# Fused GNN block on one core: sums of the attention stage loaded one group ahead, its softmax in six parts, small work moved between engines and stages

## The chip, the cores and the metric

The kernel runs on one core of one Trainium2 chip. The metric is the device time of one execution in microseconds (us).

## The reference, cut to what matters

Four graph layers follow one another, each as `x = x + layer(relu(layernorm(x)))`, over 100000 nodes with 128 features. They share 25000 edges (src, dst), sorted by dst. The second layer is the attention, which the change is about:

```python
x = leaky(x, 0.01) @ W1.T + b1
h = (x @ Wg.T).reshape(N, H, C)                  # H = 4 heads
alpha = leaky(a_src[src] + a_dst[dst], 0.2)
amax = segment_max(alpha, dst)
ex = exp(alpha - amax[dst])
coeff = ex / (segment_sum(ex, dst)[dst] + 1e-16)
out = segment_sum(h[src] * coeff[:, :, None], dst).reshape(N, H * C) + bias_g
out = leaky(out, 0.01) @ W2.T + b2
```

The third layer is a hypergraph convolution on the same edges, with a bias b (`L2_gnn_b`, the kernel's constant K2); the fourth is a tensor product over the edges.

## The kernel before, in words

The edges lie in 196 tiles of 128, in 49 groups of 4 tiles (NG = 49). Six stages run one after the other, and at the end of each all engines meet (`stage_end`). Stage 3 is the attention ("GAT" and "GATSUM"), stage 4 the first half of the hypergraph layer ("HYP").

Each engine has its own program. In stage 3 each is an unrolled loop `for s in range(SLOTS)`; one pass is called a slot here, and SLOTS = NG + SUMS_AFTER + 1. In slot s, with k = s - SUMS_AFTER for the group whose sum is made (SUMS_AFTER = 20):

- **POOL** (L797 to L806) gathers the source and the target rows of a group from the node table with eight indirect DMAs (L803), up to four groups ahead, by `GAT["taken"]`. It is not bound to slots.
- **DVE** (L2233): `attend(s)` (L2068) subtracts constants from the gathered rows (L2074, L2076, L2077), copies four columns of each row away (L2078, L2079), makes the layernorm's statistics (L1937, L1927) and, once ACT has the square roots (L1353), its scales (L1945, L1946). Then `product(k)` (L2210) multiplies the loaded h by the coefficients that PE has spread, `chain_products(k-1)` (L2225) sums along the sorted edges with a scan, and `leaky(k-2)` (L2230) finishes the activation.
- **PE** (L1074): `spread(k)` (L1061), the answers to softmax steps (L1028, L1033, L1037, L1055), `delta(k-3)` (L1069), `turn(s)` (eight transposes, L1012), `project(s-1)` (L1022 to L1024).
- **ACT** (L1471): roots and normalisation of group s (L1353, L1360), `rows_on(s-1)` (L1422), `keep(s-2)` (L1413, L1415), the softmax part's loads, exps and stores, `biased(k-1)` (L1461), `keep_sums(k-4)` (L1467, and its DMA, L1469).
- **SP** (L636): `store(s-2)` of logits and h (L632, L634), each after ACT's keep of the same slot; then `load_for_sums(k)` (L512): coefficients (L519), h (L523, named gat_h), flags (L524). It waits, for the first group of a part, for the stored coefficients, and for the spread and the scan of three groups earlier (a ring of SRING = 3).

The softmax is done in parts, CHUNKS, of 12 or 13 groups. For a part that ends before group b, the logits come back from DRAM with 64 edges a lane (`load_lanes`, slot b+2). Then 12 steps `soften(c, n)` (L2122) run in slots b+3 to b+6, three a slot (L84), between DVE's other work; most end in a question that PE answers. The coefficients are stored in slot b+6 (L1449). ACT loads its exp table for the exps (L1438, L1444) and then the sqrt table again (L1353).

In stage 4 (L2271) `front(G)` adds the attention's result to the rows kept in `big` (L2274) and makes statistics; then the group before is scanned (L1951), and `scale(G)` follows. POOL gathers four tiles a group (L730). Two further stages follow.

Of the kernel before, what the change touches and what calls it, by code (L numbers as in the profile page):

```python
# [27 lines left out]
H, C = 4, 32  # L28
# [38 lines left out]
CHUNKS = [(0, 13), (13, 25), (25, 37), (37, 49)]  # L67
SUMS_AFTER = 20
WIDEST = 104
# [117 lines left out]
def build_gnn(nc, x, src, dst, edge_attr_4, edge_attr_8, edge_weight, node_vec1, node_vec1_n2,  # L187
# [22 lines left out]
    with ctx:  # L210
# [10 lines left out]
        work = sb("work", [P, 15360])  # L221
# [82 lines left out]
        rows_c, run_c = work[0:H, 15020:15020 + 2 * WIDEST], work[0:H, 15230:15230 + WIDEST + 2]  # L304
        kept_max = [work[0:H, 15340 + k:15341 + k] for k in range(2)]
        kept_sum = [work[0:H, 15342 + k:15343 + k] for k in range(2)]
        drop, start_sum, scale_c = (work[0:H, 15344 + k:15345 + k] for k in range(3))
        scale_all, first_in = work[:, 15347:15348], work[:, 15348:15349]
        assert max(lanes_of(c) for c in range(len(CHUNKS))) <= WIDEST

# [51 lines left out]
        GAT = loop_sems("gat", "var dev taken norm h hT hTs al hh kept logits")  # L362
# [165 lines left out]
        def _(sp):  # L528
# [107 lines left out]
            for s in range(SLOTS):  # L636
                if 2 <= s < NG + 2:
                    store(group(s - 2))
                if 0 <= s - SUMS_AFTER < NG:
                    load_for_sums(sp, group(s - SUMS_AFTER))  # L640
# [51 lines left out]
        def _(pool):  # L692
# [104 lines left out]
            def body(G):  # L797
                if G.from_(UNROLL):
                    pool.wait_ge(GAT["taken"], G.g - (UNROLL - 1))
                for of, to in ((idx["src_d"], big[:, G.g * GROUP * ROW:(G.g + 1) * GROUP * ROW]), (idx["dst_d"], rows_r[G.place])):  # L800
                    for t in range(GROUP):
                        at_ = G.g * GROUP + t
                        g_.indirect_dma_start(to[:, t * ROW:(t + 1) * ROW], None, table,  # L803
                                              bass.IndirectOffsetOnAxis(ap=of[:, at_:at_ + 1], axis=0)
                                              ).then_inc(rows_in.of(G), 16)
# [34 lines left out]
        def _(pe):  # L840
# [185 lines left out]
            def lanes_to_rows(L):  # L1026
                asked_next()
                T.transpose(bank[7][0:H, 0:L], ends_c[0:L, :], ident[0:L, 0:L])  # L1028
                T.transpose(bank[7][0:H, WIDEST:WIDEST + L], endz_c[0:L, :], ident[0:L, 0:L]).then_inc(answered, 1)

# [187 lines left out]
        def _(act):  # L1218
# [189 lines left out]

            def keep(G):
                act.wait_ge(GAT["al"], G.g + 1)  # L1410
                if G.from_(2):
                    h_stored.wait(act, "GAT", G.before(2))
                S_.activation(lg_r[G.slot][0:H, :], bank[3][0:H, :], ACT.Identity, bias=cols[0:H, 4:5]).then_inc(GAT["logits"], 1)  # L1413
                act.wait_ge(GAT["hh"], G.g + 1)
                S_.activation(hst_r[G.slot], bank[2][:, :], ACT.Identity, bias=cols[:, 3:4]).then_inc(GAT["kept"], 1)  # L1415
# [55 lines left out]
            for s in range(SLOTS):  # L1471
                k = s - SUMS_AFTER
                if s < NG:
                    G = group(s)
                    deviations(G, GAT, W8)
                    norm(G, GAT, lambda t: v8[G.slot][:, t * P:(t + 1) * P], v8[G.slot], W8, small[G.slot])
# [4 lines left out]
                for c, (_, b) in enumerate(CHUNKS):  # L1481
# [4 lines left out]
                    if s == b + 6:  # L1486
                        store_coefficients(c)
                if 0 <= k - 1 < NG:
                    biased(group(k - 1))
                if 0 <= k - 4 < NG:  # L1490
                    keep_sums(group(k - 4))
# [86 lines left out]
        def _(dve):  # L1578
# [489 lines left out]
            def attend(G):  # L2068
                rows_in.wait(dve, "GAT", G)
                if G.from_(2):  # L2070
# [4 lines left out]
                need(order.off)  # L2075
                done(V.tensor_tensor(rs[:, :, 0:D], rs[:, :, 0:D], over(wts["K2"][:, :], GROUP), ALU.subtract))  # L2076
                done(V.tensor_tensor(t4(v8[G.slot])[:, GROUP:W8], rd[:, :, 0:D], over(wts["K1"][:, :], GROUP), ALU.subtract))  # L2077
                done(V.tensor_copy(cols4(sc_s, G, 16).rearrange("p (t c) -> p t c", c=4), rs[:, :, D:ROW]))  # L2078
                V.tensor_copy(cols4(sc_d, G, 16).rearrange("p (t c) -> p t c", c=4), rd[:, :, D:ROW]  # L2079
                              ).then_inc(GAT["taken"], 1)  # L2080
                need(order.off)
                statistics(G, GAT, lambda t: v8[G.slot][:, t * P:(t + 1) * P], W8)
                scales(G, GAT, W8)
# [9 lines left out]
            def run_row(L, op1, op0, initial, forward):  # L2093

                link(V.tensor_copy(rows_c[:, 0:WIDEST + L], bank[7][0:H, 0:WIDEST + L]))
                if forward:
                    ask(V.tensor_tensor_scan(run_c[:, 1:L + 1], rows_c[:, WIDEST:WIDEST + L], rows_c[:, 0:L], initial, op0, op1))
                else:
                    ask(V.tensor_tensor_scan(run_c[:, L - 1::-1], rows_c[:, WIDEST + L - 1:WIDEST - 1:-1], rows_c[:, L - 1::-1], initial, op0, op1))
# [133 lines left out]
            for s in range(SLOTS):  # L2233
                k = s - SUMS_AFTER
                if s < NG:
                    attend(group(s))
                steps = steps_at(s)
# [6 lines left out]
                if 0 <= k - 1 < NG:  # L2244
                    chain_products(group(k - 1))
# [7 lines left out]
            assert SLOTS - SUMS_AFTER - 1 == NG  # L2253
            s4 = sc_s[:, :].rearrange("p (t c) -> p t c", c=4)
# [16 lines left out]
            def front(G):  # L2271
                rows_in.wait(dve, "HYP", G)
                r = cols4(big, G, GROUP * ROW).rearrange("p (t c) -> p t c", c=ROW)[:, :, 0:D]
                V.tensor_tensor(r, r, t4(in_r[G.place]), ALU.add).then_inc(HYP["taken"], 1)  # L2274
# [169 lines left out]
```

## Time and profile before

| | us |
|---|---|
| median of 3 runs | 3442.6 (3440.16 to 3443.26) |
| profiled execution, its own time | 3443.02 |
| its span in the profile | 3441.2 |
| busy in the span: PE, DVE | 1724.7, 1917.5 |
| busy in the span: ACT, POOL | 1098.5, 2314.4 |

Busy time is a sum over six stages with different limits: POOL, the busiest engine, is busy for 67% of the span. The chip moved 437.26 MB, 127 GB/s over the span. The mean granted clock of TensorE is 0.674 of full speed.

### The profile page before, as it was taken

The numbers are of one execution on the slowest core, as the hardware profiler recorded it, in microseconds if no ns is written. First come the engines' busy times: TensorE is split into PE (matmuls) and PEld (weight loads), VectorE is DVE, ScalarE is ACT, GpSimd is POOL, SyncE is SP. The second block draws the span as 40 slices with busy tenths as digits, with TensorE's granted clock in tenths as the row PEclk, the third lists the DMA queues.
The fourth block names the chain that finished last, engine by engine and source line by source line (L and its number), as shares of the span: only waits on it lengthen the run. The fifth ranks groups of instructions, "written<-read, shape, count | busy, mean of one in ns | idle before, by whom it ended". The sixth has DMA issues, their size and how long they took to land.

```text
span 3441.2 us, 37840 instructions
## 1 busy us (share of the span) xinstructions
PE 1724.7 (50%) x7833; PEld 1286.0 (37%) x7833; DVE 1917.5 (56%) x6452; ACT 1098.5 (32%) x2977; POOL 2314.4 (67%) x1989
## 2 busy tenths in 40 slices
PE   1441008887425533343345333667777646555553
PEld 1441006777302212111123233445555535445543
DVE  7974448878524634434436577533333338666664
ACT  1321006765325533333332455322222222221220
POOL 4776877888877753343200577688888878888887
PEclk9655558989757866666665555666666658666676
DMA  8999993556522332222224355556555546555554
GB/s 186 259 314 361 338 338 78 62 62 113 67 53 79 83 81 76 66 82 76 59 70 130 100 131 130 115 110 117 114 113 112 117 110 139 113 116 110 117 112 75
DMA packets 429398, 437.26 MB, mean 127 GB/s; under 512 B 63107, under 2 KB 354798, under 8 KB 428976
## 3 DMA queue, kind: packets, MB, share of 16 engines
q0 software_dynamic: 128576, 130.98, 23.8%
q1 hardware_dynamic: 237472, 240.03, 22.8%
q10 hardware_dynamic: 63251, 65.24, 6.7%
q14 instruction: 76, 0.62, 0.1%
q8 instruction: 23, 0.38, 0.0%
HBM read 248.75 MB, written 187.31 MB: 127 GB/s over the span
## 4 chain that ended last, share of the span: by engine, by line
POOL 51%; issue 18%; DVE 10%; DMA 8%; ACT 7%; PE 5%; ACTq 1%; SPq 1%; DVEq 0%; POOLq 0%
POOL out_dram L744 25%; POOL work L730 11%; POOL big L730 6%; DMA work<-gat_h 4%; ACT work L1360 4%; POOL big L776 3%; POOL work L776 3%; POOL big L803 2%; POOL work L803 2%; DVE work L1937 2%; PE bank L1069 1%; PE bank L953 1%; DVE work L2225 1%; DMA out_dram<-big,idx_add_s 1%; ACT work L1422 1%
## 5 line engine op out<-in xcount | busy, mean ns | idle before, releaser
L1951 DVE TENSOR_TENSOR_SCAN work<-work,bank 128x512 f32<-128x512 bf16 (+1 forms) x294 | 364.1, 1264 | 314.2 <-PE bank L953 288.2
L803 POOL DMA_INDIRECT big<-out_dram,idx_src_d x196 | 188.6, 962 | 292.1 <-DVE sc_d L2079 236.7
L730 POOL DMA_INDIRECT work<-d,idx_run_d x196 | 187.3, 955 | 273.5 <-DVEq L335 214.1
L744 POOL DMA_INDIRECT out_dram<-work,idx_add_s x196 | 313.1, 1597 | 63.5 <-issue 59.4
L744 POOL DMA_INDIRECT out_dram<-big,idx_add_d x196 | 314.8, 1606 | 59.7 <-issue 59.1
L744 POOL DMA_INDIRECT out_dram<-big,idx_add_s x196 | 307.6, 1569 | 61.4 <-issue 56.1
L1353 ACT ACTIVATE work<-work,eps_col 128x4 f32<-128x4 f32 (+1 forms) x196 | 58.6, 299 | 662.0 <-DVE work L1927 661.2
L730 POOL DMA_INDIRECT big<-x_by_edge,idx_e_s x196 | 217.5, 1110 | 74.1 <-issue 59.4
L953 PE MATMUL bank<-ident,work 128*128 128x128 f32 x392 | 105.3, 421 | 292.6 <-ACT work L1360 170.5
L1360 ACT ACTIVATE work<-work 128x128 f32<-128x128 f32 x588 | 236.7, 480 | 47.8 <-DVE work L1946 47.8
L730 POOL DMA_INDIRECT work<-he,idx_last_s x196 | 191.9, 979 | 75.5 <-issue 59.4
L730 POOL DMA_INDIRECT work<-s,idx_e_d x196 | 191.7, 978 | 62.0 <-issue 59.4
L2210 DVE TENSOR_TENSOR work<-work,bank 128x512 f32<-128x512 f32 x49 | 33.7, 687 | 348.9 <-PE bank L1061 263.4
L803 POOL DMA_INDIRECT work<-out_dram,idx_dst_d x196 | 186.5, 951 | 59.7 <-issue 59.7
L1360 ACT ACTIVATE work<-big,work 128x128 f32 (+1 forms) x392 | 161.3, 482 | 156.9 <-DVE work L2284 102.1
L1061 PE MATMUL bank<-work,heads_b 12*128 12x512 bf16 x49 | 29.5, 602 | 326.6 <-DMA work<-gat_h 326.6
L953 PEld LDWEIGHTS bank<-ident,work 128*128 128x128 f32 x392 | 67.6, 210 | 326.3 <-ACT work L1360 128.2
L1012 PE MATMUL bank<-ident,work 128*128 128x128 f32 x392 | 91.3, 412 | 164.4 <-ACT work L1360 93.2
L1171 PE MATMUL bank<-ident,work 128*128 128x128 f32 x196 | 49.9, 403 | 239.9 <-ACT work L1360 239.9
L776 POOL DMA_INDIRECT work<-in_x_dram,idx_dst_x x100 | 103.8, 1038 | 65.3 <-issue 29.9
L1148 PEld LDWEIGHTS bank<-work 128*128 128x128 f32 x392 | 117.7, 323 | 74.9 <-issue 74.9
L1012 PEld LDWEIGHTS bank<-ident,work 128*128 128x128 f32 x392 | 79.1, 222 | 178.0 <-issue 177.9
(406 smaller groups left out, 5316.0 us busy)
## 6 DMA issues: line engine op xcount, KB each, us to landing
out_dram<-work SPq DMA_DIRECT2D x57, 726.0 KB, 9.0
work<-in_x_dram SPq DMA_DIRECT2D x57, 704.0 KB, 10.2
edge_w<-work SPq DMA_DIRECT2D x49, 512.0 KB, 2.8
work<-edge_w ACTq DMA_DIRECT2D x49, 512.0 KB, 3.6
work<-flags_src SPq DMA_DIRECT2D x98, 128.0 KB
gat_h<-work SPq DMA_DIRECT2D x49, 256.0 KB
work<-gat_h SPq DMA_DIRECT2D x49, 256.0 KB
work<-flags_dst SPq DMA_DIRECT2D x98, 128.0 KB
```

What stands on the lines that cost most here:

```text
L730: g_.indirect_dma_start(to, None, table_ap, bass.IndirectOffsetOnAxis(ap=f[:, at_:at_ + 1], axis=0)).then_inc(of_rows(name).of(G), 16)
L744: g_.indirect_dma_start(table[:, :], bass.IndirectOffsetOnAxis(ap=of[:, at_:at_ + 1], axis=0), row, None, compute_op=ALU.add).then_inc(add ...
L776: g_.indirect_dma_start(edge_r[g % RING][:, t * ROW:t * ROW + D], None, x, bass.IndirectOffsetOnAxis(ap=idx["dst_x"][:, at_:at_ + 1], axis ...
L803: g_.indirect_dma_start(to[:, t * ROW:(t + 1) * ROW], None, table, bass.IndirectOffsetOnAxis(ap=of[:, at_:at_ + 1], axis=0)).then_inc(rows ...
L953: last = T.transpose(out[:, t * P:(t + 1) * P], of[:, t * P:(t + 1) * P], ident[:, :])
L1012: last = T.transpose(bank[t // 4][:, t % 4 * P:(t % 4 + 1) * P], v8[G.slot][:, t * P:(t + 1) * P], ident[:, :])
L1148: last = T.matmul(bank[7][:, 0:TILES], hot_s[:, t * P:(t + 1) * P], place_s[:, t * TILES:(t + 1) * TILES], start=isinstance(G.g, int) and ...
L1171: last = T.transpose(bank[0][:, t * P:(t + 1) * P], h_r[G.slot][:, t * P:(t + 1) * P], ident[:, :])
L1353: S_.activation(s[:, 104:104 + tiles], s[:, 81:81 + 2 * tiles:2], ACT.Sqrt, bias=eps_col[:, :]).then_inc(S["dev"], 1)
L1360: last = S_.activation(h[:, t * P:(t + 1) * P], v(t), ACT.Relu, bias=stat[:, 8 + t:9 + t], scale=stat[:, t:t + 1])
L1937: done(V.bn_stats(s[:, 16 + 6 * t:22 + 6 * t], v(t)))
L1951: return V.tensor_tensor_scan(to, flag_b[G.place][rows, :], of, before if G.from_(1) else 0.0, ALU.mult, ALU.add)
```

## The change: what it does

The softmax is done in six parts, five of nine groups and one of four, in place of four. Sums stand 16 groups behind attention in place of 20, so there are 66 slots in place of 70. SP loads the data of a group's sum one slot earlier. On DVE, `chain_products` goes ahead of `scales` and `product`. The subtraction of K2 goes from stage 3 into stage 4's `front`. The copies of four columns go from DVE to ACT (`weights`), with a semaphore on which POOL waits as well. ACT does `keep_sums` ahead of `biased`. Small buffers are laid out for at most 72 lanes in place of 104.

```diff
@@ -64,9 +64,8 @@
 STRAIGHT = 7
 SIGN = -2147483648
 FS = 64
-CHUNKS = [(0, 13), (13, 25), (25, 37), (37, 49)]
-SUMS_AFTER = 20
-WIDEST = 104
+CHUNKS = [(0, 9), (9, 18), (18, 27), (27, 36), (36, 45), (45, 49)]
+SUMS_AFTER = 16
 SLOTS = NG + SUMS_AFTER + 1
 SRING = 3
...
@@ -636,8 +635,8 @@
             for s in range(SLOTS):
                 if 2 <= s < NG + 2:
                     store(group(s - 2))
-                if 0 <= s - SUMS_AFTER < NG:
-                    load_for_sums(sp, group(s - SUMS_AFTER))
+                if 0 <= s + 1 - SUMS_AFTER < NG:
+                    load_for_sums(sp, group(s + 1 - SUMS_AFTER))
             stage_end(sp, 3)
@@ -797,6 +796,7 @@
             def body(G):
                 if G.from_(UNROLL):
                     pool.wait_ge(GAT["taken"], G.g - (UNROLL - 1))
+                    pool.wait_ge(GAT["weights"], G.g - (UNROLL - 1))
                 for of, to in ((idx["src_d"], big[:, G.g * GROUP * ROW:(G.g + 1) * GROUP * ROW]), (idx["dst_d"], rows_r[G.place])):
                     for t in range(GROUP):
                         at_ = G.g * GROUP + t
...
@@ -1406,6 +1406,13 @@
             stage_end(act, 2)
+            def weights(G):
+                rows_in.wait(act, "GAT", G)
+                rs = cols4(big, G, GROUP * ROW).rearrange("p (t c) -> p t c", c=ROW)
+                rd = rows_r[G.place].rearrange("p (t c) -> p t c", c=ROW)
+                S_.copy(cols4(sc_s, G, 16).rearrange("p (t c) -> p t c", c=4), rs[:, :, D:ROW])
+                S_.copy(cols4(sc_d, G, 16).rearrange("p (t c) -> p t c", c=4), rd[:, :, D:ROW]).then_inc(GAT["weights"], 1)
+
             def keep(G):
                 act.wait_ge(GAT["al"], G.g + 1)
                 if G.from_(2):
@@ -1472,6 +1479,7 @@
                 k = s - SUMS_AFTER
                 if s < NG:
                     G = group(s)
+                    weights(G)
                     deviations(G, GAT, W8)
                     norm(G, GAT, lambda t: v8[G.slot][:, t * P:(t + 1) * P], v8[G.slot], W8, small[G.slot])
                 if 0 <= s - 1 < NG:
@@ -1485,10 +1493,10 @@
                         exps(c)
                     if s == b + 6:
                         store_coefficients(c)
+                if 0 <= k - 4 < NG:
+                    keep_sums(group(k - 4))
                 if 0 <= k - 1 < NG:
                     biased(group(k - 1))
-                if 0 <= k - 4 < NG:
-                    keep_sums(group(k - 4))
             for k in range(SLOTS - SUMS_AFTER - 4, NG):
                 keep_sums(group(k))
             d1_stored.wait_all(act, "GATSUM")
@@ -2072,15 +2080,11 @@
                 rs = cols4(big, G, GROUP * ROW).rearrange("p (t c) -> p t c", c=ROW)
                 rd = rows_r[G.place].rearrange("p (t c) -> p t c", c=ROW)
                 done(V.tensor_tensor(t4(v8[G.slot])[:, 0:GROUP], rs[:, :, 0:D], over(wts["K1"][:, :], GROUP), ALU.subtract))
-                need(order.off)
-                done(V.tensor_tensor(rs[:, :, 0:D], rs[:, :, 0:D], over(wts["K2"][:, :], GROUP), ALU.subtract))
-                done(V.tensor_tensor(t4(v8[G.slot])[:, GROUP:W8], rd[:, :, 0:D], over(wts["K1"][:, :], GROUP), ALU.subtract))
-                done(V.tensor_copy(cols4(sc_s, G, 16).rearrange("p (t c) -> p t c", c=4), rs[:, :, D:ROW]))
-                V.tensor_copy(cols4(sc_d, G, 16).rearrange("p (t c) -> p t c", c=4), rd[:, :, D:ROW]
-                              ).then_inc(GAT["taken"], 1)
+                V.tensor_tensor(t4(v8[G.slot])[:, GROUP:W8], rd[:, :, 0:D], over(wts["K1"][:, :], GROUP), ALU.subtract
+                                ).then_inc(GAT["taken"], 1)
+                dve.wait_ge(GAT["taken"], G.g + 1)
                 need(order.off)
                 statistics(G, GAT, lambda t: v8[G.slot][:, t * P:(t + 1) * P], W8)
-                scales(G, GAT, W8)
             def heads_of(ap, h, L):
                 return ap[0:L, h * FS:(h + 1) * FS]
...
@@ -2234,6 +2238,10 @@
                 k = s - SUMS_AFTER
                 if s < NG:
                     attend(group(s))
+                if 0 <= k - 1 < NG:
+                    chain_products(group(k - 1))
+                if s < NG:
+                    scales(group(s), GAT, W8)
                 steps = steps_at(s)
                 for c, n in steps:
                     soften(c, n)
@@ -2241,8 +2249,6 @@
                     product(group(k))
                 for c, n in steps:
                     soften(c, n + 1)
-                if 0 <= k - 1 < NG:
-                    chain_products(group(k - 1))
                 if 0 <= k - 2 < NG:
                     leaky(group(k - 2))
                 for c, n in steps:
@@ -2251,6 +2257,7 @@
                 leaky(group(k))
             dve.wait_ge(GATSUM["z"], NG)
             assert SLOTS - SUMS_AFTER - 1 == NG
+            dve.wait_ge(GAT["weights"], NG)
             s4 = sc_s[:, :].rearrange("p (t c) -> p t c", c=4)
             d4 = sc_d[:, :].rearrange("p (t c) -> p t c", c=4)
@@ -2271,6 +2278,7 @@
             def front(G):
                 rows_in.wait(dve, "HYP", G)
                 r = cols4(big, G, GROUP * ROW).rearrange("p (t c) -> p t c", c=ROW)[:, :, 0:D]
+                link(V.tensor_tensor(r, r, over(wts["K2"][:, :], GROUP), ALU.subtract))
                 V.tensor_tensor(r, r, t4(in_r[G.place]), ALU.add).then_inc(HYP["taken"], 1)
                 dve.wait_ge(HYP["taken"], G.g + 1)
                 plain(dve)
```

## Rows read from the trace of the kernel before

**Rows 1.** The page's costliest groups: busy us, mean ns, idle before, and who ended it.

```profile
L2210 DVE TENSOR_TENSOR work<-work,bank 128x512 f32<-128x512 f32 x49 | 33.7, 687 | 348.9 <-PE bank L1061 263.4
```

**Rows 2.** Busy time by stretches of stages 3 and 4, all engines.

```profile
987.00:1109.00 122.00, 66.36 (x149) 25.08 (x150) 58.50 (x276) 62.80 (x149) 92.58 (x97) 0.67 0.27 74
...
1149.00:1196.00 47.00, 26.20 (x76) 10.44 (x77) 38.51 (x171) 29.21 (x60) 35.73 (x38) 0.80 0.28 77
1232.00:1346.00 114.00, 43.38 (x124) 21.23 (x124) 42.69 (x156) 40.71 (x89) 51.96 (x55) 0.66 0.29 77
1346.00:1442.00 96.00, 31.24 (x105) 16.43 (x104) 49.09 (x193) 31.45 (x65) 30.29 (x32) 0.64 0.23 64
...
1914.00:2170.00 256.00, 93.71 (x381) 74.59 (x382) 175.36 (x637) 137.65 (x431) 187.28 (x196) 0.50 0.51 123
```

**Rows 3.** Timeline, start of slot 12, attention only.

```profile
1109.11 0.76 DVE L2074 TENSOR_TENSOR work<-big,w_K 128x512 f32<-128x512 f32 x1 [4.51 <-DMA work<-out_dram,idx_dst_d]
```

**Rows 4.** Chain of waits in the slot from 1289 to 1309: start, us, what.

```profile
1301.39 4.26 DMA work<-gat_h
...
1305.70 0.61 PE bank L1061
...
1308.86 0.61 DVE work L2074
```

**Rows 5.** Timeline of the same slot: start, us, instruction, idle before it.

```profile
1289.16 1.92 PE L1012 MATMUL bank<-ident,work 128*128 128x128 f32 x8
...
1289.47 0.72 ACT L1461 ACTIVATE work<-work,cols 128x512 f32<-128x512 f32 x1 [7.97 <-PE bank L1069]
1289.84 0.69 DVE L2074 TENSOR_TENSOR work<-big,w_K 128x512 f32<-128x512 f32 x1
...
1290.69 0.37 ACTq L1469 DMA_DIRECT2D d<-work  x1
...
1293.75 1.13 PE L1024 MATMUL bank<-work,w_WF 128*128 128x512 f32 x2
...
1294.45 0.30 ACT L1353 ACTIVATE work<-work,eps_col 128x8 f32<-128x8 f32 x1 [3.79 <-DVE work L1927]
...
1295.23 3.18 ACT L1360 ACTIVATE work<-work 128x128 f32<-128x128 f32 x8 [0.47 <-DVE work L1946]
...
1298.32 1.04 ACT L1422 COPY work<-bank 128x512 f32<-128x512 f32 x2
...
1299.84 0.66 ACT L1415 ACTIVATE work<-bank,cols 128x512 f32<-128x512 f32 x1
```

**Rows 6.** Timeline of the tail: first instructions of steps 0, 3, 9, and the last of step 11.

```profile
1811.81 0.42 DVE L2130 SCALAR_TENSOR_TENSOR rec_s<-rec_s 96x256 f32<-96x256 f32 x1 [4.62 <-DMA rec_s<-gat_logits]
...
1822.42 0.35 DVE L2095 COPY work<-bank 4x200 f32<-4x200 f32 x1 [0.58 <-issue]
...
1838.73 0.35 DVE L2095 COPY work<-bank 4x200 f32<-4x200 f32 x1 [0.58 <-issue]
...
1849.92 0.16 DVE L2204 COPY work<-bank 128x1 f32<-128x1 f32 x1 [0.69 <-PE bank L1055]
```

**Rows 7.** Timeline of ACT at a load of the exp table.

```profile
1150.15 1.28 ACT L1438 ACT_TABLE_LOAD   x1
...
1151.45 0.20 ACT L1438 ACTIVATE exp_warm<-zero_col 128x1 f32<-128x1 f32 x1
```

**Rows 8.** Timeline of the end of stage 3: two scans of the tail, first gather of stage 4.

```profile
1891.35 1.28 DVE L2225 TENSOR_TENSOR_SCAN work<-work 128x512 f32<-128x512 bf16 x1
...
1894.83 1.28 DVE L2225 TENSOR_TENSOR_SCAN work<-work 128x512 f32<-128x512 bf16 x1
...
1914.56 0.94 POOL L730 DMA_INDIRECT work<-d,idx_run_d  x1 [214.07 <-DVEq L335]
```

**Rows 9.** Stage 4: all uses of L2274 (ns, first and last start), and the scan's wait in one group.

```profile
L2274 DVE TENSOR_TENSOR big<-big,work x49: 691/693/746, 1920.9 to 2163.7; 128x512 f32 x44, 128x512 f32<-128x512 f32 x5
...
1954.80 1.28 DVE L1951 TENSOR_TENSOR_SCAN work<-work,bank 128x512 f32<-128x512 bf16 x1 [0.73 <-PE bank L953]
```

More of the change, by code:

```diff
@@ L220, in build_gnn @@
         big = sb("big", [P, TILES * ROW])
-        work = sb("work", [P, 15360])
+        work = sb("work", [P, 15296])
         rec = sb("rec", [P, TILES * REC])
@@ L303, in build_gnn @@
         ends_c, endz_c, carry_c = (work[:, 15008 + 4 * k:15012 + 4 * k] for k in range(3))
[L304 to L309, printed above, removed]
+        rows_c, run_c = work[0:H, 15020:15020 + 2 * 72], work[0:H, 15164:15164 + 74]
+        kept_max = [work[0:H, 15240 + k:15241 + k] for k in range(2)]
+        kept_sum = [work[0:H, 15242 + k:15243 + k] for k in range(2)]
+        drop, start_sum, scale_c = (work[0:H, 15244 + k:15245 + k] for k in range(3))
+        scale_all, first_in = work[:, 15247:15248], work[:, 15248:15249]
+        assert max(lanes_of(c) for c in range(len(CHUNKS))) <= 72
         weights_in = sem("weights_in")
@@ L361, in build_gnn @@
         GCN = loop_sems("gcn", "var dev norm h diag turned chained delta kept")
-        GAT = loop_sems("gat", "var dev taken norm h hT hTs al hh kept logits")
+        GAT = loop_sems("gat", "var dev taken weights norm h hT hTs al hh kept logits")
         MAPS = loop_sems("maps", "step ranked counted signed")
@@ L1028, in lanes_to_rows @@
                 T.transpose(bank[7][0:H, 0:L], ends_c[0:L, :], ident[0:L, 0:L])
-                T.transpose(bank[7][0:H, WIDEST:WIDEST + L], endz_c[0:L, :], ident[0:L, 0:L]).then_inc(answered, 1)
+                T.transpose(bank[7][0:H, 72:72 + L], endz_c[0:L, :], ident[0:L, 0:L]).then_inc(answered, 1)
             def row_to_lanes(L, row):
@@ L2093, in run_row @@
             def run_row(L, op1, op0, initial, forward):
-                link(V.tensor_copy(rows_c[:, 0:WIDEST + L], bank[7][0:H, 0:WIDEST + L]))
+                link(V.tensor_copy(rows_c[:, 0:72 + L], bank[7][0:H, 0:72 + L]))
                 if forward:
-                    ask(V.tensor_tensor_scan(run_c[:, 1:L + 1], rows_c[:, WIDEST:WIDEST + L], rows_c[:, 0:L], initial, op0, op1))
+                    ask(V.tensor_tensor_scan(run_c[:, 1:L + 1], rows_c[:, 72:72 + L], rows_c[:, 0:L], initial, op0, op1))
                 else:
-                    ask(V.tensor_tensor_scan(run_c[:, L - 1::-1], rows_c[:, WIDEST + L - 1:WIDEST - 1:-1], rows_c[:, L - 1::-1], initial, op0, op1))
+                    ask(V.tensor_tensor_scan(run_c[:, L - 1::-1], rows_c[:, 71 + L:71:-1], rows_c[:, L - 1::-1], initial, op0, op1))
             def take_carry(L):
```

## The prediction

> **What bounds the kernel now.** The page's costliest groups come first, since they show who waits for whom: the product L2210 sat idle for 348.9 us in 49 uses, most of it until PE's spread L1061 [rows 1]. That lies in the attention stage, which ends at 1914.6 us. I call one pass of its loop a slot. The busy time by stretches then shows three regimes [rows 2]. In slots 0 to 15 there is attention only, and POOL starts a gather every 1.26 us (97 in 122). In slots 20 to 48, attention and sums together, no engine is busy for half of the time. The third regime is such slots with softmax steps: the four from 1346 to 1442 take 24 us each. With only attention a slot is its eight gathers, 10.05 us, and DVE waits 4.5 of them for rows [rows 3]; POOL is the bound there. With sums it is 18.9 us, and the chain of waits for one slot says why [rows 4]: ACT has kept group s-2 at 1300.50 [rows 5], only then does SP ask for the gat_h of this very slot's sum, it lands 4.26 us after its issue, PE spreads, DVE multiplies, scans, adds, and starts the next attention at 1308.86. That is the whole ring: attention, ACT, SP, load, PE, sum, one behind the other.
>
> **Loads a group ahead.** SP now asks in slot s for the sum of slot s+1. The ring is cut: product(k) finds its data there, and the load has the next slot's attention to land in. What is late next is worked out from t=0, the start of a slot's first L2074.
> DVE: from L2074 to the sqrt L1353 it is 4.6 now [rows 5]; without L2076 (of L2274's form, 0.69 [rows 9]) and two small copies, 0.85 in all, the variance is there at 3.8. From the spread's end to the next L2074 2.55 are seen [rows 4], which I split into product 0.6, scan 1.2, leaky 0.65. The scan now stands ahead of scales, so norm is ready at 5.5; product and leaky end the slot at 6.7.
> ACT, all from [rows 5]: from L1353 to L1360 0.78 is seen, here 1.6, since the scan lies between. From L1360's start to L1415's end it is 5.27, so group s-2 is kept at 10.8. Biased, keep_sums and its DMA issue took 1.59 (1289.47 to 1291.06), with the wait that now stands ahead of biased 1.7. Then the two moved copies: no ACT copy of 128x16 is shown, the nearest row is L1353, 0.30 for 128x8, so 0.6 for both; bounds 0.2 (beside the wait for rows) and 1.2. ACT is ready again at 13.1, 9.3 us after the 3.8 at which it began.
> PE: turn starts behind L1422's copies (their end is 4.13 after L1360's start), at 9.6; from turn to the end of projection is 5.7 (1289.16 to 1294.88 [rows 5]): 15.3. The load, issued at about 11.6, lands at 15.9, spread ends at 16.5, product and leaky at 17.8. That must be before the second slot from here: 8.9 us a slot. The load is still on a ring, but on one of two slots.
> POOL: 10.05. So a free slot costs 9.3 while POOL has rows in store (it may be up to four groups ahead), else 10.05. Its new wait, on ACT's copies, ends by 4 in the slot, with three groups of store behind it: nothing.
>
> **Six parts.** The cost of one part is read where no attention hides it, in the tail [rows 6]. Steps 0 to 2 take 10.6 us, 3 to 8, two slots, 16.3, and 9 to 11 11.35; each slot holds 2.45 of sum work, the second and fourth 1.6 of waiting for PE. Softmax alone: 8.2, 9.8, 7.3, in all 25.3. Lanes go from 104 to 72, which only the short row scans feel. With attention (6.7) slot A is 14.9. B and C are 13.4+9.8, plus 2.3 in B, because PE has delta, turn and project (7.9) to do after A's last answer before it spreads, plus 0.7 in C: 26.2. D is 6.7+7.3+2.3=16.3; then E, whose product waits for PE until 9.1: 10.4. Sum 67.8. With four free slots one part of nine groups costs 67.8+37.2=105.0, above POOL's 90.5, so POOL stays ahead and does not count. In slot D SP waits for this part's coefficients and takes their first load directly behind; they are ready at 15.9 of D, 2.5 to store and 4.8 to issue and load give 6.9 of E, under PE's 7.9: covered, by 1 us. Behind that SP wait stands only the next group's store. If the cover is gone, five slots lose the excess.
>
> **ACT's tables.** Each part loads the exp table and the sqrt table back. The trace has 1.28 us for a load and the next ACTIVATE 0.02 behind it [rows 7]. The load back fits between ACT's last work at 2.4 of C and the sqrt at 3.8: nothing. The Trainium skill (ScalarE: Activation LUTs, What ACT_TABLE_LOAD costs) speaks against this: it puts a drain of about 1.38 us behind every load, 2.66 in all. By that, slots B and C would each lose up to 1.3, an estimated 13 us over five parts; the rows show no such gap, and I go by them.
>
> **The sum of the stage.** Slots 0 to 11 as now, to 1109.1 [rows 3]. Slots 12 to 15, the first part, 47 now [rows 2], less 0.85 each: 43.6. Slot 16 waits for coefficients and load: 10.5. Slots 17 to 20: 37.2. Slots 21 to 47: three times 105.0. Slot 48: 14.9. That makes 1530.3. Tail: slot 49 11.8, 50 12.4 (PE's last projection), 51 11.3, 52 10.6 plus 3.6 waiting for lanes that are asked for only once slot 51 has freed them, 53 and 54 16.4, 55 11.3; together 77.4: 1607.7. Free tail: 3.48 a slot now [rows 8], set by ACT doing biased before keep_sums, so that delta, keep and biased follow one another. Turned round, PE's spread and delta and DVE's 2.5 remain; bounds 2.6 and 3.5, I take 3.0. Ten such slots instead of 14. Slot 64's scan is at 1631.7, and the stage ends 19.7 after it as now [rows 8]: 1651.4 instead of 1914.6, 263.2 less.
>
> **K2 moved to the hypergraph stage.** One 128x512 subtraction and its wait, 0.85 a group, 49 groups. The groups come 5.06 apart (1920.9 to 2163.7, 48 steps), and DVE waits 0.73 ahead of its scan for PE [rows 9], which hides most: 0.1 to 0.2 is left. I take 8 us; bounds 0 and 0.85x49=42 (no gain: an instruction is added, nothing leaves).
>
> Execution shown: 3443.0 (span 3441.2 and 1.8 outside), 0.4 above the median of 3442.6. 3443.0-263.2+8=3187.8: **3188**.
>
> **Rivals.** (a) *The two-slot ring is longer than worked out*: loads land in 7 rather than 4.3 us, because twice the bytes fall into a slot, and PE's answers come later. For it: margins of about 1 us at spread and at slot E. Against: DMA is busy 0.29 of the time [rows 2]. Free slots 12 and softmax slots 2 more: 20x2.7+13x2=80, and K2 up to 34 more: 3268, at most 3302. (b) *POOL alone decides*: the softmax slots overlap better, slots 12 to 48 at 10.05 are 372 instead of 421: 3139. Against: DVE and PE work of slots A to E, which nothing in the diff takes away. (c) *Slower: the load is not ahead in effect*, which is also the case of the change not doing what it says. Place: SP's queue. load(k+1) stands behind store(s-2) and behind waits on spread and chained of group k-2; if one of these comes only with this slot's sum, the ring closes again, 18.9 for a free slot and 24 for one with softmax: (20x18.9+13x24)/33=20.9 on average. It decides from 19.4 a slot (805.5 now from slot 12 on, less 43.6, less 121.1 for tail and end, over 33). 1.5x33+8 more: 3500. Against: chained(k-2) is a scan of slot s-1. (d) *POOL slows down under a busier DVE.* Gathers mean 0.954 us where DVE is busy 48%, 0.940 where it is busy 82% [rows 2]: no sign of it. At 30% more, 12.3 a slot from 12 to 48 is 455: 3222. The Trainium skill (GPSIMD Engine Reference, Specifications) gives the ground for it: POOL shares its SBUF interfaces with VectorE and contends with instructions that have two SBUF inputs, as most here have.
>
> **Numbers.** Forecast 0.64 (3150 to 3230), (a) 0.23, (b) 0.07, (d) 0.03, (c) 0.03. The range 3140 to 3290 leaves out (c), the end of (a) and half of (b). A measurement here can tell about 0.2%, 7 us, from no change: faster 0.96, within it 0.01, slower 0.03.
>
> **What would show it.** After: L1061 hardly waits for gat_h; L2074 to L2074 is 9 to 10 us in free slots, 12 to 16 in softmax slots; slot 48 begins near 1515, the gathers of the next stage near 1651; tail scans come 3 us apart, L2274 about 5.2. Free slots of 12 or more with spread waiting for gat_h would mean (a); near 19, (c).

## The result, and the profile after

| | before | after |
|---|---|---|
| median, us | 3442.9 (3440.2 to 3447.1) | 3153.6 (3153.0 to 3162.9) |
| profiled execution, us | 3443.0 | 3153.3 |
| its span, us | 3441.2 | 3151.5 |
| first gather of stage 4, us | 1914.6 | 1623.3 |

The ratio is 0.9165, with a 95% interval of 0.9146 to 0.9184. The forecast was 3188: the mechanism is the one foretold, and 34 us more than foretold are gone, 28 of them in stage 3.

Lines of the page show the change at a glance: the engines' shares of the chain that ended last, before and after, and POOL's gathers of source rows after.

```profile
POOL 51%; issue 18%; DVE 10%; DMA 8%; ACT 7%; PE 5%; ACTq 1%; SPq 1%; DVEq 0%; POOLq 0%
...
POOL 43%; DVE 17%; issue 16%; DMA 11%; PE 5%; ACT 4%; SPq 1%; ACTq 1%; DVEq 1%; POOLq 0%
...
L803 POOL DMA_INDIRECT big<-out_dram,idx_src_d x196 | 196.8, 1004 | 62.2 <-issue 58.8
```

POOL's gathers now wait for nothing but their own issue, 0.3 us each, and the product, at the top of [rows 1] with 348.9 us of idle time, is no longer among the costliest groups. The windows (busy time of PE, PEld, DVE, ACT and POOL, then the granted clock, the DMA share and GB/s) show how much denser stage 3 has become. The first is one whole part, slots 21 to 29; the second lies in stage 4, to be held against the last line of [rows 2].

```profile
1204.00:1302.00 98.00, 63.10 (x225) 31.76 (x224) 76.37 (x295) 67.51 (x159) 75.14 (x76) 0.77 0.51 140
...
1640.00:1880.00 240.00, 91.10 (x371) 72.75 (x372) 199.81 (x650) 136.61 (x416) 178.59 (x183) 0.50 0.54 124
```

Where no engine was busy for more than 51% of the time [rows 2], four now are busy for 64 to 78%, the granted clock is 0.77 in place of 0.64 to 0.66, and DMA moves 140 GB/s in place of 64 to 77.

The chain of waits through slots 25 to 28, the last one behind a part's steps and three free ones, is the ring of the prediction (start, us, what):

```profile
1258.43 0.61 DVE work L2083
1259.07 1.66 DVE work L1945 x8
1261.51 1.17 DVE work L2229
1263.01 2.00 ACT work L1360 x5
...
1266.19 0.95 ACT work L1429 x2
...
1267.72 0.58 ACT work L1422
1269.17 3.79 DMA work<-gat_h
1273.47 0.57 issue
1274.04 0.75 DVE work L2234
1274.78 0.60 DVE work L2082
1275.38 0.63 DVE work L2083
...
1286.15 5.11 DMA work<-gat_h
1291.31 0.62 PE bank L1061
...
1293.90 0.61 DVE work L2083
```

From L2083 by attention, ACT's keep and the load to L2083 again it is 16.95 us, then 18.5: one turn of the ring, but two slots to each turn, where [rows 4] had one. The load takes 3.8 and 5.1 us (4.26 before). ACT has a chain of its own in the same slots, nearly as long (timeline):

```profile
1270.38 0.30 ACT L1353 ACTIVATE work<-work,eps_col 128x8 f32<-128x8 f32 x1 [0.20 <-DVE work L1935]
1272.04 3.18 ACT L1360 ACTIVATE work<-work 128x128 f32<-128x128 f32 x8 [1.36 <-DVE work L1954]
...
1278.26 0.72 ACT L1468 ACTIVATE work<-work,cols 128x512 f32<-128x512 f32 x1 [0.47 <-ACT work L1474]
1278.89 0.19 ACT L1413 COPY sc_s<-big 128x16 f32<-128x16 f32 x1
1278.98 0.20 ACT L1414 COPY sc_d<-work 128x16 f32<-128x16 f32 x1
1279.09 0.30 ACT L1353 ACTIVATE work<-work,eps_col 128x8 f32<-128x8 f32 x1
```

Root to root is 8.7 us, and the second root starts directly behind the two moved copies. They start 0.09 apart, so that together they hold ACT for some 0.2 us.

The stage against the sum of the prediction, read from the starts of L2082 and of the scan L2229 (in the tail a slot starts with its scan):

| term | foretold | measured |
|---|---|---|
| slots 12 to 20 | 91.3 | 95.8 |
| slot A / B+C / D / E of the first part of nine | 14.9 / 26.2 / 16.3 / 10.4 | 15.0 / 24.0 / 14.5 / 8.8 |
| free slot with attention and sum | 9.3 | 8.8 (mean of 12, 7.2 to 10.0) |
| a part of nine groups | 105.0 | 97.5, 99.7, 96.8 |
| slot 48 | 14.9 | 17.7 |
| tail, slots 49 to 55 | 77.4 | 67.3 |
| free tail, slots 56 to 63 | 24.0 | 23.2 |
| from the scan of slot 64 to the end | 19.7 | 16.8 |
| end of stage 3 | 1651.4 | 1623.3 |
| from there to the end of the span, against before | +8 | +1.6 |

Rows of the timeline in the free tail and at the stage's end, to be held against [rows 8], and the group of L2281 against [rows 9]:

```profile
1589.98 1.28 DVE L2229 TENSOR_TENSOR_SCAN work<-work 128x512 f32<-128x512 bf16 x1 [0.20 <-DVE work L2234]
1591.18 0.66 DVE L2214 TENSOR_TENSOR work<-work,bank 128x512 f32<-128x512 f32 x1
1591.76 0.74 DVE L2234 SCALAR_TENSOR_TENSOR work<-work,cols 128x512 f32<-128x512 f32 x1
1592.71 1.28 DVE L2229 TENSOR_TENSOR_SCAN work<-work 128x512 f32<-128x512 bf16 x1 [0.20 <-DVE work L2234]
...
1623.30 0.95 POOL L729 DMA_INDIRECT work<-d,idx_run_d  x1 [135.76 <-DVEq L334]
```

```profile
L2281 DVE TENSOR_TENSOR big<-big,w_K x49: 691/693/733, 1629.6 to 1877.6; 128x512 f32 x44, 128x512 f32<-128x512 f32 x5
```

The free tail goes in steps of 2.73 us, with DVE busy for all of a step except 0.2: it is now DVE's own work, not ACT's order, that sets it. The groups of stage 4 come 5.17 apart (248.0 / 48) in place of 5.06: 5 us.

### The profile page after: what moved, and what is told of

The parts are those of the page before. It is cut to its first block, busy times and chain, and to the rows that moved or that the text cites. A ratio compares the mean times of both kernels' runs of the same rounds, so it can differ in the third digit from the quotient of the medians.

```text
span 3151.5 us, 38262 instructions
## 1 busy us (share of the span) xinstructions
PE 1684.2 (53%) x7869; PEld 1255.5 (40%) x7869; DVE 1943.7 (62%) x6528; ACT 1123.3 (36%) x3087; POOL 2332.8 (74%) x1989
## 4 chain that ended last, share of the span: by engine, by line
POOL 43%; DVE 17%; issue 16%; DMA 11%; PE 5%; ACT 4%; SPq 1%; ACTq 1%; DVEq 1%; POOLq 0%
POOL out_dram L743 26%; POOL work L729 11%; DMA work<-in_x_dram 5%; POOL big L803 3%; POOL work L803 3%; ACT work L1360 2%; DVE work L1945 2%; DVE work L1959 1%; DVE work L490 1%; DMA big<-in_x_dram 1%; DVE big L1892 1%; SPq L578 1%; DMA out_dram<-big,idx_add_s 1%; DVE big L1634 1%; DMA work<-gat_h 1%
## 5 line engine op out<-in xcount | busy, mean ns | idle before, releaser
L953 PE MATMUL bank<-ident,work 128*128 128x128 f32 x392 | 104.0, 417 | 301.3 <-ACT work L1360 176.6
L803 POOL DMA_INDIRECT big<-out_dram,idx_src_d x196 | 196.8, 1004 | 62.2 <-issue 58.8
L803 POOL DMA_INDIRECT work<-out_dram,idx_dst_d x196 | 194.4, 992 | 59.7 <-issue 58.2
L953 PEld LDWEIGHTS bank<-ident,work 128*128 128x128 f32 x392 | 66.8, 207 | 334.6 <-ACT work L1360 129.0
L1171 PE MATMUL bank<-ident,work 128*128 128x128 f32 x196 | 50.6, 408 | 239.6 <-ACT work L1360 239.6
L1012 PE MATMUL bank<-ident,work 128*128 128x128 f32 x392 | 80.5, 374 | 175.3 <-ACT work L1360 89.9
L964 PE MATMUL bank<-work 128*128 128x128 f32 x392 | 63.5, 312 | 159.5 <-ACT work L1360 145.5
L1148 PE MATMUL bank<-work 128*128 128x196 f32 x392 | 143.3, 545 | 0.0
L1012 PEld LDWEIGHTS bank<-ident,work 128*128 128x128 f32 x392 | 67.8, 198 | 187.7 <-issue 187.6
```

The lines of the kernel that those rows point to most:

```text
L953: last = T.transpose(out[:, t * P:(t + 1) * P], of[:, t * P:(t + 1) * P], ident[:, :])
L964: T.matmul(bank[G.slot][:, c], h_r[G.slot][:, c], diag_r[G.slot][:, c], start=True, stop=True)
L1012: last = T.transpose(bank[t // 4][:, t % 4 * P:(t % 4 + 1) * P], v8[G.slot][:, t * P:(t + 1) * P], ident[:, :])
L1148: last = T.matmul(bank[7][:, 0:TILES], hot_s[:, t * P:(t + 1) * P], place_s[:, t * TILES:(t + 1) * TILES], start=isinstance(G.g, int) and ...
```

## The experiments

All edits are made to the kernel after, if not said otherwise. "Stage 3" is the time from the first attention (L2082) to the first gather of stage 4: 634 us in the kernel after, 989 to 1623. Differences in us against after are differences of the ratios times 3443, since the chips differ a little; each ratio's interval is some 5 to 9 us wide to either side. A difference between two versions is then known to about 9 us, so that differences of 2 and 4 us below can't be told from nothing by the whole time, and those of 9 us hardly. Lengths of stages and slots are read from one profiled execution each. Where the code is the same, they too scatter: from the last addition of rows in stage 4 (L2281 in the kernel after) to the end of the span it is 1272.6 to 1282.6 us in the fourteen kernels.

### Where the gain comes from: the load alone, and all but the load

```diff
-                if 0 <= s + 1 - SUMS_AFTER < NG:
-                    load_for_sums(sp, group(s + 1 - SUMS_AFTER))
+                if 0 <= s - SUMS_AFTER < NG:
+                    load_for_sums(sp, group(s - SUMS_AFTER))
```

> The changed kernel with one part undone: SP asks for a sum's data in the slot of that sum again. Theory (the gain is the cut ring): variance at 3.8, square roots and scales 1.6, ACT 5.3, load 5.1, spread 0.6, product and leaky 1.3, so a free slot is about 17.7 us and one with softmax about 23; 33 slots with sums then take some 650 us where the changed kernel needs 345: 3440 to 3480 us in all, as slow as before. Rival (the moved work, the order on DVE and ACT, carries at least half): below 3330 us.

Measured: 3459.6 us, ratio 1.0035 (1.0019 to 1.0051). Free slots take 16.4 to 18.6 us, 17.7 on average as in the theory, softmax slots 23.3, 18.6, 23.3, 24.5 in the second part. In the chain of waits the whole ring lies in one slot again, here slot 24, which starts at 1310.5:

```profile
1320.52 0.58 ACT work L1422
...
1321.98 4.45 DMA work<-gat_h
...
1326.47 0.62 PE bank L1061
...
1327.17 0.69 DVE work L2214
```

The reverse puts the loads a slot ahead in the kernel before and changes nothing else:

```diff
-                if 0 <= s - SUMS_AFTER < NG:
-                    load_for_sums(sp, group(s - SUMS_AFTER))
+                if 0 <= s + 1 - SUMS_AFTER < NG:
+                    load_for_sums(sp, group(s + 1 - SUMS_AFTER))
```

> The kernel before with one part of the change alone: SP asks for a sum's data one slot earlier; four parts, 20 groups behind, old orders, K2 and copies where they were. Theory: free slots with sums go from 18.9 to 9.5 to 10 us, softmax slots from 24 to about 15, the tail keeps its 20 slots: 3160 to 3190 us. Rival (the other parts carry at least half of the gain): above 3290 us.

Measured: 3176.1 us, ratio 0.9218 (0.9197 to 0.9238), 269 us of the 287. Free slots alternate between 7.7 and 11.4; the free tail steps at 3.5. So one edit carries 94% of the gain, and without it the rest is no gain at all. The other edits do shorten the ring (17.7 us for the 18.9 before), but with sums 16 groups behind 33 slots are on it in place of 29, and two more parts of softmax come on top: slots 12 to 47 take 667.6 us in place of 652.2, and what follows them to the stage's end some 10 less.

### The parts of the softmax

CHUNKS and SUMS_AFTER (20) as before, with the buffers for 104 lanes that go with them:

```diff
-CHUNKS = [(0, 9), (9, 18), (18, 27), (27, 36), (36, 45), (45, 49)]
-SUMS_AFTER = 16
+CHUNKS = [(0, 13), (13, 25), (25, 37), (37, 49)]
+SUMS_AFTER = 20
```

> The changed kernel with four softmax parts of 13 and 12 groups and sums 20 groups behind, all else as changed. Theory: a part costs about 18 us more than five free slots, wherever it lies; two parts fewer save 36, four more slots of free tail at 2.7 us cost 11: 3125 us, within 3115 to 3140, faster than the changed kernel (3153.6). Rival (six parts are a gain, since sums start and end earlier): 3160 us or more.

Measured: 3145.2 us, ratio 0.9124 (0.9107 to 0.9141), between the two expectations: 14 us less than after, so six parts with sums 16 groups behind cost time here; the two were put back together, and this run doesn't part them. Stage 3 takes 618 us. From the start of slot 48 to the stage's end it is 115 us in place of 125, although more sums stand there: with six parts two whole series of softmax steps fall into the tail (slots 48 to 51 and 52 to 55), with four parts one does. Under the attention fewer parts save less than their steps: the free slots from 21 to 27 take 10.3 us there, and DVE waits 18.4 us for rows in them, so POOL is their bound.

### SP's order

```diff
-                if 2 <= s < NG + 2:
-                    store(group(s - 2))
                 if 0 <= s + 1 - SUMS_AFTER < NG:
                     load_for_sums(sp, group(s + 1 - SUMS_AFTER))
+                if 2 <= s < NG + 2:
+                    store(group(s - 2))
```

> The changed kernel, but in each slot SP asks for the next sum's data ahead of storing group s-2 (so not behind ACT's keep). Theory (the load is what closes the two-slot ring of free slots, 8.8 us each in the profile after): the ring falls to PE's 7.9 and ACT's 8.2 us a slot; a part of nine groups goes from 98 to about 95 us, the stage from 634.6 to 625 to 630: about 3146 us. Rival (free slots are set by POOL's gathers, the load wait only fills time): no change, 3150 to 3157.

Measured: 3155.2 us, ratio 0.9159 (0.9139 to 0.9179): no difference from after that can be told, within the rival's 3150 to 3157. Its stage 3 takes 630 us in the profile, 5 less and at the edge of the theory's 625 to 630, and the stages behind it 4 more, so a gain of a few us is not excluded. Single slots drop to 6.4 us, but the next takes 10.6 to 11.2. The chain of waits from slot 21 to 47 shows why so little comes of it: gat_h, 26 us of it in the kernel after, is gone from it, but PE's share has gone from 31 to 69 us, and POOL's gathers stand in it for 21. The same order with four parts:

> Four parts and 20 groups behind (as x3) together with the loads ahead of the stores (as x4). Theory: both gains add, 3145 less about 7: 3135 to 3140 us. Rival (with four parts POOL sets more of the slots, so the load wait costs nothing there): 3143 to 3147.

Measured: 3139.6 us, ratio 0.9113 (0.9094 to 0.9132), the fastest version of the study that does all the work, at the edge of the theory's 3135 to 3140. Against four parts alone (0.9124) it is 4 us, and the intervals overlap, so it isn't shown that the two gains add. In slots 21 to 48 its DVE waits for rows 11 times (waits of DVE: us in total, times, longest), the kernel after once, for 3.6 us:

```profile
DVE work L2083 <- DMA work<-out_dram,idx_dst_d: 31.1, 11, 4.9
```

### K2, the scan, biased and the copies put back

K2's subtraction in the attention again, as in the kernel before:

```diff
+                need(order.off)
+                done(V.tensor_tensor(rs[:, :, 0:D], rs[:, :, 0:D], over(wts["K2"][:, :], GROUP), ALU.subtract))
...
-                link(V.tensor_tensor(r, r, over(wts["K2"][:, :], GROUP), ALU.subtract))
```

> The changed kernel with the K2 subtraction back in the attention stage. Theory: the hypergraph stage gains back what it lost, 5 us (5.17 to 5.06 a group); the attention stage loses 0.65 in each of 16 softmax slots that DVE fills and half of that in 20 free ones: +16, so +11 in all, 3160 to 3168 us. Rival (the move is neutral or a loss, as DVE waits in free slots anyway): 3145 to 3155.

Measured: 3167.9 us, ratio 0.9192 (0.9172 to 0.9213), 9 more than after: stage 3 takes 12 us more, and the groups of stage 4 come 5.06 apart again, 5 us less in all. By these stage times K2, moved to stage 4, costs 5 us and saves 12; the whole time alone, with intervals that overlap, would hardly tell it.

`chain_products` behind `product` again, and `scales` inside `attend`:

```diff
-                if 0 <= k - 1 < NG:
-                    chain_products(group(k - 1))
                 if s < NG:
                     scales(group(s), GAT, W8)
...
                     soften(c, n + 1)
+                if 0 <= k - 1 < NG:
+                    chain_products(group(k - 1))
```

> The changed kernel with the scan back behind product and softmax steps, and scales directly behind the statistics. Theory (the scan early fills DVE's wait for ACT's roots and for PE's late spread): free slots +0.2, slots B, D and E +1 each, since DVE reaches PE's backlog 1.2 us earlier and then waits: +10 to +20, 3163 to 3173 us. Rival (a matter of order only, the sum of work decides): within 3 us of 3153.

Measured: 3181.1 us, ratio 0.9228 (0.9208 to 0.9248), 22 more, 8 above the upper end of what was expected. Slots B and D grow by 1.7 us on average and E by 0.9, free slots go from 8.8 to 9.1, and slots 12 to 47 take 13 us more in all. The other 8 us stand from slot 48 to the stage's end, where the expectation had put nothing: the free tail steps unevenly at 2.5 to 3.7 us.

`biased` ahead of `keep_sums` on ACT again:

```diff
-                if 0 <= k - 4 < NG:
-                    keep_sums(group(k - 4))
                 if 0 <= k - 1 < NG:
                     biased(group(k - 1))
+                if 0 <= k - 4 < NG:
+                    keep_sums(group(k - 4))
```

> The kernel after with ACT's biased ahead of keep_sums again. Theory: this order matters where delta, keep_sums and biased follow one another without attention between them, that is in the free tail alone: its slots go from 2.73 back to about 3.5 us (nine or ten of them, 7 to 8 us), free slots with attention stay near 8.8; total 3158 to 3164 us. Rival: ACT is on the ring of the attention slots as well, and the wait ahead of biased adds half a microsecond or more to each of 33 slots: 3170 us or more. Second rival: the order is worth nothing, under 3157.

Measured: 3166.1 us, ratio 0.9192 (0.9177 to 0.9208), 9 more than after; stage 3 takes 642 us. The free tail steps at 3.48 again (timeline of DVE):

```profile
1604.21 1.28 DVE L2229 TENSOR_TENSOR_SCAN work<-work 128x512 f32<-128x512 bf16 x1 [0.20 <-DVE work L2234]
1606.14 0.69 DVE L2214 TENSOR_TENSOR work<-work,bank 128x512 f32<-128x512 f32 x1 [0.64 <-PE bank L1061]
...
1607.69 1.28 DVE L2229 TENSOR_TENSOR_SCAN work<-work 128x512 f32<-128x512 bf16 x1 [0.20 <-DVE work L2234]
```

Free slots with attention stay at 8.7, so the order counts from slot 48 on alone, as the theory had it (10 us more from there to the stage's end, nothing more ahead of it); the median lies 2 us above its range.

The two copies on DVE again, directly behind L2083:

```diff
+                V.tensor_copy(cols4(sc_s, G, 16).rearrange("p (t c) -> p t c", c=4), rs[:, :, D:ROW])
+                V.tensor_copy(cols4(sc_d, G, 16).rearrange("p (t c) -> p t c", c=4), rd[:, :, D:ROW]
+                              ).then_inc(GAT["weights"], 1)
...
-                    weights(G)
```

> The kernel after with the two copies of four columns on DVE again (K2 stays in stage 4). Theory of the prediction: ACT's chain sets the free slot, so taking 0.3 us of copies from ACT shortens each of the 36 slots from 13 on, 3140 to 3149 us. Rival: ACT does these copies while it waits for the variance anyway, and the ring runs through DVE's attention, PE, ACT and the load; two copies more on DVE ahead of the statistics lengthen it by 0.2 to 0.3 us a slot: 3157 to 3166 us. In between (3150 to 3156): where the copies stand is worth nothing.

Measured: 3160.7 us, ratio 0.9176 (0.9160 to 0.9191), against 0.9165 (0.9146 to 0.9184). The intervals overlap, and its stage 3 takes 632 us, 2 less than after: where the copies stand is worth nothing that can be told here. Free slots are 9.1 in place of 8.8, the 0.2 to 0.3 that the rival gave, made up for ahead of slot 21 and in slot 48. The theory falls. The rival is neither shown nor refuted: the median lies in its range, but its stage 3 did not get longer.

### PE's share

Delta's eight matmuls are issued twice, with the same operands and result:

```diff
+                for t in range(GROUP):
+                    T.matmul(bank[5 + G.slot][:, t * P:(t + 1) * P], z_s[G.slot][:, t * P:(t + 1) * P],
+                             wts["W2T"][:, :], start=True, stop=True)
```

> The changed kernel with the matmuls of delta in the attention stage (the group called L1069) made twice, with the same result: PE gets 1.2 to 2.1 us more a slot. Theory (PE's backlog of delta, turn, project ahead of the spread sets slots B, D and E, is on the two-slot ring of free slots, and sets the free tail): 1 us more in a free slot, 1.2 to 2 in B, D and E, 1 to 2 in each free tail slot; 3185 to 3210 us. Rival (DVE, ACT and POOL alone set the slots; PE has room): below 3165 us.

Measured: 3175.1 us, ratio 0.9215 (0.9187 to 0.9242), 17 more; 15 of them in stage 3. It lies between the two expectations. The free tail keeps its 2.7 and free slots theirs (8.7 on average). In a part A, B, D and E are 0.6, 1.1, 1.4 and 0.8 us longer and C is 0.6 shorter; slots 48 to 56 add 7. So PE stands in the path of the softmax slots, and in free slots and the free tail it does not show.

### Does POOL decide?

In every kernel of the study with the load ahead, except the two of this section, POOL issues its 392 gathers nearly without a break up to about 1490 us: its waits for others come to 2 us in the kernel after and to 8 at most. In the kernel before they are 142 us up to 1530 (the line below) and 237 up to its last gather, at 1700.

```profile
POOL big L803 <- DVE sc_d L2079: 142.1, 14, 15.8
```

That looks as if POOL decided the stage, and rival (b) with it. The test leaves out one gather in eight, that of the last tile's target rows, so that this tile works on old data:

```diff
-                        [("GCN", 64), ("GAT", 128), ("HYP", 64), ("HYPSUM", 64), ("TP", 64)],
+                        [("GCN", 64), ("GAT", 112), ("HYP", 64), ("HYPSUM", 64), ("TP", 64)],
...
-                    for t in range(GROUP):
+                    for t in range(GROUP if of is idx["src_d"] else GROUP - 1):
```

> The kernel after with seven row gathers a group in the attention stage in place of eight: the last tile's target rows are left out, and that tile works on old data. In all kernels with the load ahead POOL issues its 392 gathers of this stage without a break. Either way slots 0 to 12 fall by about 16 us (13 x 1.25). Theory: POOL alone decides up to slot 48 as well; slots 12 to 48, 389.8 us in the kernel after, fall by 25 us or more (POOL's own pace would allow 46); total 3112 us or less. Rival: the ring of two slots and the softmax steps decide there, and only the 22.4 us of DVE's waits for rows can go, 10 to 22 of them; total 3115 to 3128 us. Second rival: nothing goes beyond slot 12, 3132 us or more.

Measured: 3132.2 us, ratio 0.9094 (0.9076 to 0.9112), 24 us less than after, above the ranges of the theory and of the first rival and at the edge of the second's. Slots 0 to 11 fall from 10.0 to 8.8 us each, 14 us in all; slots 12 to 47 only from 389.8 to 382.9, and of these it is slots 12 to 20 that fall, by 12 us, while slots 21 to 47 rise by 5. The second rival, nothing beyond slot 12, holds from slot 21 on, but not for the nine slots ahead of it. POOL has its waits back:

```profile
POOL big L803 <- ACT sc_d L1414: 35.6, 13, 6.5
```

So in the kernel after the engine that never waits is not the one that decides from slot 21 on. It and the ring run at nearly the same pace, and only where rows were waited for, in the slots of the first part, does less work for POOL show. The same in the version with four parts and the loads first:

> The same seven gathers in the kernel with four parts and the loads ahead of the stores (3139.6 us). There DVE waits 58 us for rows in slots 12 to 48. Theory: POOL is the bound of that kernel's attention; 16 us go in slots 0 to 12 and 35 us or more after it; total 3090 us or less. Rival: its ring is close behind, and only 16 + 15 us go: 3108 us or more.

Measured: 3104.8 us, ratio 0.9003 (0.8988 to 0.9018). Slots 12 to 47 fall by 17 us, from 378.1 to 360.7, near the rival's 15 and far from the theory's 35: POOL did hold that kernel there, for 17 us, and the next limit is close behind. Seven free slots of it, by windows:

```profile
1309.00:1369.00 60.00, 44.25 (x164) 19.87 (x162) 44.84 (x163) 50.03 (x124) 45.87 (x47) 0.89 0.60 162
```

8.6 us a slot, with ACT, the fourth of the busy times, busy for 50.0 of 60. The chain of waits through the same slots has no load in it. It is still a ring of two slots, 16.9 us from attention to attention, and goes from ACT's normalisation and copies (L1430) through PE's turn (L1013), projection (L1023 to L1025) and spread (L1062):

```profile
1319.20 0.61 DVE work L2084
...
1327.15 0.95 ACT work L1430 x2
...
1328.24 1.88 PE bank L1013 x8
1330.12 1.77 PE bank L1023 x2
...
1336.12 0.61 DVE work L2084
```

## Why the prediction was right, and where its sum was off

**The bound and the load ahead.** Right, and shown from both sides: the load alone gives 269 us, all but the load gives a loss of 0.35%. Two slots to a ring (8.9 foretold; 8.5 and 9.3 by the chain above) and ACT's chain (9.3 foretold, 8.7 by the timeline) are what stands next to each other in free slots. Of the 0.6 by which ACT's term was too long, 0.4 are the copies: 0.6 taken from the nearest row, 0.2 measured, at the lower bound.

**Softmax slots.** B+C, D and E came out 2.2, 1.8 and 1.6 us shorter. The term taken for it here is PE's delta, turn and project, 7.9 us from rows of a stretch with a granted clock of 0.66. With the slots packed closer the part's clock is 0.77, and they take 6.2 in slot B (timeline):

```profile
1219.09 2.00 PE L1069 MATMUL bank<-w_W2T,work 128*128 128x128 f32 x8
1219.34 0.69 DVE L2082 TENSOR_TENSOR work<-big,w_K 128x512 f32<-128x512 f32 x1 [0.49 <-PE bank L1029]
...
1225.26 0.39 PE L1061 MATMUL bank<-work,heads_b 12*128 12x512 bf16 x1
```

Delta still takes 2.00 us at the half clock there; turn takes 1.58 for the 1.92 of [rows 5]. A longer PE (delta twice) lengthens these slots, which agrees; that the granted clock is the whole of the difference was not tried. With 0.5 a free slot this is the 21 us of the three parts.

**The tables.** This step missed. The load back to the sqrt was put at nothing, since ACT would be done at 2.4 of slot C. A part loads the exp table twice, for a first small use (L1445) in the slot ahead of A and for the exps in B, and so there are two loads back, in A and in C; the one in A was left out. ACT does keep_sums and biased first, and the load back comes behind them, as in slot 48, slot A of its part:

```profile
1505.13 1.28 ACT L1353 ACT_TABLE_LOAD   x1
1506.42 0.30 ACT L1353 ACTIVATE work<-work,eps_col 128x8 f32<-128x8 f32 x1
1506.76 0.20 DVE L1953 RECIPROCAL work<-work 128x8 f32<-128x8 f32 x1 [3.42 <-ACT work L1353]
```

DVE's scales wait for this root 3.4 us, and slot 48 took 17.7 in place of 14.9. In each of the three parts ahead of it the two waits come to 1.6 to 3.1 us, 1.1 of it in C. The wait goes with how late ACT comes to the load: with the copies on DVE, ACT came to this load back at 3.9 us of slot 48 and not at 6.7, the wait is 0.6, and slot 48 takes 14.9. The root starts 0.01 behind the end of the load, though: the drain that the Trainium skill gives (ScalarE: Activation LUTs, What ACT_TABLE_LOAD costs) isn't seen here either, and the load costs its own 1.28 and its place in the queue.

**Slots 12 to 20.** 4.5 us longer than foretold, and this is the second miss. Slots 17 to 20 were put at 9.3 each, on the condition that POOL has rows in store. It had none yet: DVE waits 2.5 to 3.7 us for rows at the start of each (18.8 us in six of the slots 12 to 20), and the four take 42.7 in place of 37.2. With seven gathers they take 34.4.

**The tail.** 10 us shorter: slot 52 was given 3.6 us of waiting for lanes, and DVE waits 1.0 for them. The other slots are 0.9 to 2.0 us shorter each; what makes them so was not tried. The view of DVE's waits from 1498 to 1587:

```profile
DVE work L2214 <- PE bank L1033: 6.8, 4, 4.7
...
DVE rec_s L2134 <- DMA rec_s<-gat_logits: 1.0, 1, 1.0
```

The free tail was given to PE and DVE together and put at 3.0, where 2.73, near the lower bound of 2.6, is DVE's own pace; with `biased` first it goes back to 3.48. The drain behind it is shortened by the same order, to 16.8 for the 19.7 foretold; with `biased` first it is 22.3.

**K2.** 5 us in stage 4 where 8 were foretold, hidden as argued. That only 1.6 are left at the end of the span says nothing of K2: behind stage 4 the time scatters by more than that from kernel to kernel, as said above.

**The rivals.** (a) The longer ring: a load did take up to 5.1 us, but the mean slot got shorter, not longer. (b) POOL alone: the time (3153.6) lies nearer to its 3139 than to the forecast, and POOL runs without a break; the run with seven gathers shows that it isn't the bound from slot 21 on all the same. (c) The load not ahead in effect: that is what the first experiment builds, 3460 for the 3500 given; it takes 17.7 a free slot and not 18.9. (d) POOL slower: true and small. Its busy time and gathers by windows, for attention alone and for slots 30 to 38:

```profile
985.00:1109.00 124.00, 93.84 (x100) 0.72 0.28 75
...
1302.00:1402.00 100.00, 77.13 (x76) 0.80 0.52 140
```

A gather takes 0.94 us in the first and 1.015 in the second, 8% more.

What stays open: why six parts were 14 us dearer than four is read from slots and not isolated, and why the scan's place costs 8 us in the tail was not tried. Put back one at a time, the scan, K2, `biased` and the copies cost 22, 9, 9 and 4 us and the parts give 14, 30 in sum, where all of them together are worth 18; with some 9 us of doubt on each, it can't be told whether the effects add.

## What to carry to other kernels

When no engine is busy for half of a stretch, follow one chain of waits round and ask how many slots it spans; one load asked for a slot earlier was worth 269 of 287 us here, and the other five edits without it were worth nothing. After such a change don't take the engine that never waits for the bound: take a little of its work away and see whether the time goes with it. Durations read in a loose stretch are too long for a tight one where TensorE stands in the path, and work that hides under a main loop in the middle stands bare in its tail: 9 of the 16 us that six parts cost in stage 3 stand from slot 48 on.

## What the runs showed of the hardware

- The eight 128x128 matmuls of delta take 1.16 us in a window at granted clock 1.00 (2.4 GHz) and 2.00 in one at 0.50 (1.2 GHz). Closing the waits lifted the mean granted clock of a part from 0.64 to 0.66 [rows 2] to 0.77; with the load ahead as the only edit it is 0.74 from 1230 to 1346 us and 0.80 from 1346 to 1442. The sum went by the slower rows. The windows of the kernel after around the delta at 1273.3 and the one at 1219.1:

```profile
1270.00:1276.00 6.00, 2.84 (x12) 1.36 (x11) 4.51 (x14) 4.43 (x13) 4.50 (x5) 1.00 0.67 176
1217.00:1222.00 5.00, 3.10 (x16) 3.10 (x17) 4.33 (x17) 0.81 (x3) 3.88 (x4) 0.50 0.72 201
```

- With DVE busy for 77% and DMA for 0.52 in place of 0.28, a gather's mean goes from 0.94 to 1.015 us; half of the gathers still take 0.945, single ones up to 1.5 there and 2.0 at 1153.1. The Trainium skill (GPSIMD Engine Reference, Specifications) names SBUF interfaces that POOL shares with VectorE; the trace agrees in the direction, but DMA traffic grew in the same stretch, and no run here tells the two apart.
- A 256 KB load from DRAM that took 4.26 us from issue to landing took 3.8 and 5.1 us in the two turns of the ring shown above, when the traffic around it had doubled.
